# Query and key parts for the attention scores: two fp32r parts in row groups of TensorE instead of three bf16 parts

## The diff under test

q and k are split into two fp32r parts instead of three bf16 parts. ScalarE writes the high part straight from PSUM and squares from PSUM; VectorE makes the low part with one subtraction from PSUM, so the bank is held until that has been done. The score stack has 3 x 16 rows and the row of the shift, 49, in fp32r. The four heads lie in two pairs: one head of a pair from partition 0, the other from partition 64, so the two score matmuls of a pair use different row groups. A block of q loads takes 6 DMAs instead of 4, one of keys and values 5 instead of 7. The parts in DRAM are in 4-byte numbers. (The like edits in `row_max`, in the counts of semaphores and in the store of the shift are left out.)

```diff
@@ -49,8 +49,9 @@
 SUB = QT // P
 C = D // P
 HM = P // DK
-PARTS = 3
-ROWS = 6 * DK
+PARTS = 2
+ROWS = 3 * DK
+PAIR = P // 2
 VW = DK + 1
 SCALE = DK ** -0.5
 EPS = 1e-5
@@ -122,9 +123,9 @@
         self.unused, self.carried = self.sb("unused", [1, 192], F32), 0
         self.flag = self.sb("flag", [1, 2], I32)
 
-        self.qs = nc.dram_tensor("q_parts", [B, H, PARTS * DK, S], BF16).ap()
-        self.ks = nc.dram_tensor("k_parts", [B, H, PARTS * DK, S], BF16).ap()
-        self.ms = nc.dram_tensor("minus_shift", [B, H, S], BF16).ap()
+        self.qs = nc.dram_tensor("q_parts", [B, H, PARTS * DK, S], F32).ap()
+        self.ks = nc.dram_tensor("k_parts", [B, H, PARTS * DK, S], F32).ap()
+        self.ms = nc.dram_tensor("minus_shift", [B, H, S], F32).ap()
         self.vs = nc.dram_tensor("v_ones", [B, NG, NKB, P, G * VW], F32).ap()
 
     def sb(self, name, shape, dt, ctx=None):
@@ -225,22 +226,19 @@
         sem = lambda name: k.sem(f"{name}_{layer}")
         self.sums = sb("sums", [P, 32], BF16)
         self.bias = sb("bias", [P, 4], F32)
-        self.qf = sb("qf", [P, 4, QT], F32)
-        self.part = sb("part", [P, 4, PARTS, QT], BF16)
-        self.rest = sb("rest", [P, 2, QT], F32)
+        self.part = sb("part", [P, 4, PARTS, QT], F32R)
         self.sq = sb("sq", [P, 4, QT], BF16)
         self.v = sb("v", [P, SUB, H, VW], F32)
         self.qn = sb("qn", [40, S], F32)
         self.kn = sb("kn", [40, NT], F32)
         self.kmax = sb("kmax", [40, 1], F32)
-        self.mshift = sb("mshift", [40, S], BF16)
+        self.mshift = sb("mshift", [40, S], F32R)
         self.least = sb("least", [40, B], F32)
         self.least_row = sb("least_row", [1, B * H], F32)
         self.least1 = sb("least1", [1, 1], F32)
         self.consts, self.n_consts = sem("projection_consts"), 32 if layer == 2 else 16
         self.set = sem("ones_set")
         self.qk_ready = sem("qk_ready")
-        self.qk_copied = sem("qk_copied")
         self.part_ready = sem("part_ready")
         self.sq_ready = sem("sq_ready")
         self.split = sem("split")
@@ -268,7 +266,7 @@
 
         for n in range(4):
 
-            pe.wait_ge(self.qk_copied, at(r, 4 * NT, 4 * (t - 1) + n + 1))
+            pe.wait_ge(self.split, at(r, 4 * NT, 4 * (t - 1) + n + 1))
             if n == 2:
 
                 pe.wait_ge(self.norm_read, at(r, 2 * NT, 2 * t))
@@ -289,6 +287,7 @@
         nc, ps = self.k.nc, self.k.ps
 
         pe.wait_ge(self.sq_ready, at(r, 4 * NT, 4 * t + 4))
+        pe.wait_ge(self.split, at(r, 4 * NT, 4 * t + 4))
         for n in range(4):
             row = 32 * (n % 2)
             last = nc.tensor.matmul(ps[row:row + 32, 2 + n // 2, :], self.sums[:, :],
@@ -299,19 +298,14 @@
     def act_tiles(self, act, r, t):
         nc, ps = self.k.nc, self.k.ps
         for n in range(4):
-            qf = self.qf[:, n, :]
             act.wait_ge(self.qk_ready, at(r, 4 * NT, 4 * t + n + 1))
 
-            act.wait_ge(self.split, at(r, 12 * NT, 12 * (t - 1) + 3 * n + 1))
+            act.wait_ge(self.stored_part[n], at(r, 32 * NT, 32 * t))
             bias = self.bias[:, n:n + 1] if self.layer == 2 else 0.0
-            nc.scalar.activation(qf, ps[:, n, :], ACT.Identity, bias=bias).then_inc(self.qk_copied, 1)
-            act.wait_ge(self.qk_copied, at(r, 4 * NT, 4 * t + n + 1))
-
-            act.wait_ge(self.stored_part[n], at(r, 48 * NT, 48 * t))
-            nc.scalar.activation(self.part[:, n, 0, :], qf, ACT.Copy).then_inc(self.part_ready, 1)
+            nc.scalar.activation(self.part[:, n, 0, :], ps[:, n, :], ACT.Identity, bias=bias).then_inc(self.part_ready, 1)
             if n == 0:
                 act.wait_ge(self.norm_ready, at(r, NT, t))
-            nc.scalar.activation(self.sq[:, n, :], qf, ACT.Square).then_inc(self.sq_ready, 1)
+            nc.scalar.activation(self.sq[:, n, :], ps[:, n, :], ACT.Square, bias=bias).then_inc(self.sq_ready, 1)
 
     def act_v(self, act, r, t):
         nc, ps = self.k.nc, self.k.ps
@@ -334,18 +328,17 @@
 
     def dve_split(self, dve, r, t):
 
-        nc = self.k.nc
+        nc, ps = self.k.nc, self.k.ps
         for n in range(4):
-            rest = self.rest[:, n % 2, :]
-            step = lambda c: at(r, 12 * NT, 12 * t + 3 * n + c)
+            high = self.part[:, n, 0, :].bitcast(F32)
             dve.wait_ge(self.part_ready, at(r, 4 * NT, 4 * t + n + 1))
 
-            dve.wait_ge(self.split, step(-3))
-            nc.vector.tensor_tensor(rest, self.qf[:, n, :], self.part[:, n, 0, :], ALU.subtract).then_inc(self.split, 1)
-            dve.wait_ge(self.split, step(1))
-            nc.vector.tensor_copy(self.part[:, n, 1, :], rest).then_inc(self.split, 1)
-            dve.wait_ge(self.split, step(2))
-            nc.vector.tensor_tensor(self.part[:, n, 2, :], rest, self.part[:, n, 1, :], ALU.subtract).then_inc(self.split, 1)
+            dve.wait_ge(self.sq_ready, at(r, 4 * NT, 4 * t + n + 1))
+            if self.layer == 2:
+                nc.vector.scalar_tensor_tensor(self.part[:, n, 1, :], ps[:, n, :], self.bias[:, n:n + 1], high, ALU.add,
+                                               ALU.subtract).then_inc(self.split, 1)
+            else:
+                nc.vector.tensor_tensor(self.part[:, n, 1, :], ps[:, n, :], high, ALU.subtract).then_inc(self.split, 1)
 
     def dve_norms(self, dve, r, t):
         nc, ps = self.k.nc, self.k.ps
@@ -390,10 +383,10 @@
             dst = (k.qs, k.ks)[n // 2]
 
             alone(sp, k)
-            sp.wait_ge(self.split, at(r, 12 * NT, 12 * t + 3 * n + 3))
+            sp.wait_ge(self.split, at(r, 4 * NT, 4 * t + n + 1))
             for part in range(PARTS):
                 to = dst[bass.ds(r, 1), HM * (n % 2):HM * (n % 2) + HM, part * DK:(part + 1) * DK, t * QT:(t + 1) * QT]
-                sp.dma_start(to.rearrange("b h i s -> (b h) i s"), self.part[:, n, part, :]).then_inc(self.stored_part[n], 16)
+                sp.dma_start(to.rearrange("b h i s -> (b h) i s"), self.part[:, n, part, :].bitcast(F32)).then_inc(self.stored_part[n], 16)
 
     def sp_store_shift(self, sp, r):
         k = self.k
@@ -695,8 +683,8 @@
         sem = lambda name: k.sem(f"{name}_{layer}")
         if weights:
             weights.stage(ctx)
-        qst = sb("q_stack", [ROWS + 1, G, S], BF16)
-        kst = sb("k_stack", [ROWS + 1, G, S], BF16)
+        qst = sb("q_stack", [PAIR + ROWS + 1, G // 2, S], F32R)
+        kst = sb("k_stack", [PAIR + ROWS + 1, G // 2, S], F32R)
         vt = sb("v_keys", [P, NKB, G, VW], F32)
         prob = sb("prob", [P, NPR, 2, QT], F32)
         o_sb = sb("o_sb", [P, 2, QT], F32)
@@ -728,28 +716,31 @@
 
         def load_q(sp, r, t):
 
-            for row, n in ((0, 3), (3 * DK, 2), (5 * DK, 1)):
-                src = qs_f[bass.ds(r * G, G), 0:n * DK, t * QT:(t + 1) * QT].rearrange("h i s -> i h s")
-                sp.dma_start(qst[row:row + n * DK, :, t * QT:(t + 1) * QT], src).then_inc(q_loaded[t], 16)
-            src = ms_f[bass.ds(r * G, G), t * QT:(t + 1) * QT].rearrange("(o h) s -> o h s", o=1)
-            sp.dma_start(qst[ROWS:ROWS + 1, :, t * QT:(t + 1) * QT], src).then_inc(q_loaded[t], 16)
+            cols = slice(t * QT, (t + 1) * QT)
+            for e in range(2):
+                base = e * PAIR + 1
+                for row, n in ((0, 2), (2 * DK, 1)):
+                    src = qs_f[e, bass.ds(r, 1), 0:n * DK, :, cols].rearrange("o i p s -> (o i) p s")
+                    sp.dma_start(qst[base + row:base + row + n * DK, :, cols].bitcast(F32), src).then_inc(q_loaded[t], 16)
+                src = ms_f[e, bass.ds(r, 1), :, cols]
+                sp.dma_start(qst[base - 1:base, :, cols].bitcast(F32), src).then_inc(q_loaded[t], 16)
 
         def load_kv(sp, r, c):
 
-            row = 0
-            for part, n in ((0, 3), (1, 2), (2, 1)):
-                for _ in range(n):
-                    src = ks_f[bass.ds(r * G, G), part * DK:(part + 1) * DK, c * QT:(c + 1) * QT].rearrange("h i s -> i h s")
-                    sp.dma_start(kst[row:row + DK, :, c * QT:(c + 1) * QT], src).then_inc(kv_loaded[c], 16)
-                    row += DK
+            cols = slice(c * QT, (c + 1) * QT)
+            for e in range(2):
+                base = e * PAIR + 1
+                for row, n in ((0, 1), (DK, 2)):
+                    src = ks_f[e, bass.ds(r, 1), 0:n * DK, :, cols].rearrange("o i p s -> (o i) p s")
+                    sp.dma_start(kst[base + row:base + row + n * DK, :, cols].bitcast(F32), src).then_inc(kv_loaded[c], 16)
             src = vs_f[bass.ds(r, 1), c * SUB:(c + 1) * SUB, :, :].rearrange("b n p e -> p (b n) e")
             sp.dma_start(vt[:, c * SUB:(c + 1) * SUB, :, :].rearrange("p n j e -> p n (j e)"), src).then_inc(kv_loaded[c], 16)
 
-        qs_f = k.qs.rearrange("b h i s -> (b h) i s")
-        ks_f = k.ks.rearrange("b h i s -> (b h) i s")
-        ms_f = k.ms.rearrange("b h s -> (b h) s")
+        qs_f = k.qs.rearrange("b (g p e) i s -> e (b g) i p s", p=G // 2, e=2)
```

(59 more changed lines are left out.)

## What the kernel has to compute

```python
scores = jnp.einsum('bhqk,bhsk->bhqs', q, k) * scale
attn = jax.nn.softmax(jnp.where(causal, scores, -inf), axis=-1)
attn_out = jnp.einsum('bhqs,bhsk->bhqk', attn, v)
x = _layernorm(x + jnp.einsum('hdv,bhsv->bsd', o_w, attn_out))
...
attn = jax.nn.softmax(jnp.einsum('bqhd,bkhd->bhqk', q, k) / jnp.sqrt(hd), axis=-1)
attn_out = jnp.einsum('bhqk,bkhd->bqhd', attn, v)
gate = jax.nn.softmax(x @ W_gate + b_gate, axis=-1)
top_g, top_i = jax.lax.top_k(gate, TOP_K)
moe_out = sum over the chosen experts of top_g * (x @ W_expert + b_expert)
x = _layernorm(x + attn_out + moe_out)
```

## Baseline

| | us |
|---|---|
| time, median of 3 runs (lowest to highest) | 4203.15 (4202.99 to 4204.18) |
| span of the profiled execution | 4195.6 |
| TensorE busy | 3980.8 (95%) |
| ScalarE busy | 3381.8 (81%) |
| VectorE busy | 1240.5 (30%) |
| DMA over the span | 52 GB/s |

### Its profile

How to read it: one execution, slowest core, us unless ns; L and a number is a source line. 1 busy time by engine, 2 the same in 40 slices (tenths; PEclk the granted TensorE clock), 3 DMA queues, 4 the chain that set the end, 5 groups by cost and what they waited for, 6 DMA issues and landing times. The chain is left out here.

```text
span 4195.6 us, 75015 instructions
## 1 busy us (share of the span) xinstructions
PE 3980.8 (95%) x24512; PEld 1436.5 (34%) x24512; DVE 1240.5 (30%) x3092; ACT 3381.8 (81%) x3899; POOL 158.9 (4%) x172
## 2 busy tenths in 40 slices
PE   6769999999999799999989999999999999999998
PEld 5522222222222277777732222222222222222222
DVE  6742222222222288988820001100010000100001
ACT  5659999999999622322269999999999999999998
POOL 3320000000000000000000000000000000000000
PEclk9889999999999899999999999999999999999999
DMA  6762112121212022222211101111111111101110
GB/s 161 185 145 55 52 49 58 45 59 43 63 40 60 21 73 62 71 57 72 55 48 36 32 24 33 42 32 32 36 32 32 36 32 32 42 25 32 32 32 21
DMA packets 323819, 218.81 MB, mean 52 GB/s; under 512 B 159880, under 2 KB 316432, under 8 KB 323664
## 3 DMA queue, kind: packets, MB, share of 16 engines
q1 hardware_dynamic: 320528, 205.68, 18.9%
q0 software_dynamic: 3136, 11.54, 0.9%
HBM read 140.04 MB, written 77.07 MB: 52 GB/s over the span
## 5 line engine op out<-in xcount | busy, mean ns | idle before, releaser
L894 ACT ACTIVATE prob<-ps 128x1024 f32<-128x1024 f32 (+3 forms) x3328 | 3058.7, 974 | 158.2 <-PE ps L824 127.9
L824 PE MATMUL ps<-q_stack,k_stack 97*128 97x512 bf16 (+3 forms) x6656 | 1655.7, 370 | 46.7 <-DMA q_stack<-minus_shift 45.2
L838 PE MATMUL ps<-prob,v_keys 128*17 128x512 f32 (+2 forms) x13312 | 1673.4, 574 | 23.2 <-DVE prob L911 21.7
L824 PEld LDWEIGHTS ps<-q_stack,k_stack 97*128 97x128 bf16 x6656 | 511.9, 98 | 1669.1 <-ACT prob L894 1220.5
L955 DVE COPY o_sb<-ps 128x512 f32<-128x512 f32 x128 | 88.5, 691 | 1742.7 <-PE ps L838 1742.7
L838 PEld LDWEIGHTS ps<-prob,v_keys 128*17 128x17 f32 x13312 | 220.8, 95 | 691.4 <-ACT prob L894 498.5
L911 DVE TENSOR_TENSOR prob<-prob,mask 128x256 f32<-128x256 f32 x512 | 208.6, 428 | 567.6 <-ACT prob L894 555.1
L1378 DVE SCALAR_TENSOR_TENSOR x<-ps,comb,x 128x256 f32<-128x256 f32 x464 | 223.4, 482 | 29.5 <-PE ps L94 8.9
L94 PE MATMUL ps<-we_high,x1t_high 128*128 128x512 f32 x512 | 212.1, 414 | 9.8 <-DVE x L1378 8.4
L94 PE MATMUL ps<-we_low,x1t_high 128*128 128x512 f32 x512 | 205.3, 401 | 0.0
L1235 ACT ACTIVATE x1t_high<-ps 128x512 fp32r<-128x512 f32 x32 | 17.4, 594 | 218.6 <-PE ps L1122 218.6
(11 more groups left out here) (125 smaller groups left out, 2102.9 us busy)
## 6 DMA issues: line engine op xcount, KB each, us to landing
k_stack<-k_parts SPq DMA_DIRECT2D x768, 64.0 KB, 2.2
q_parts<-part SPq DMA_DIRECT2D x192, 128.0 KB
k_parts<-part SPq DMA_DIRECT2D x192, 128.0 KB
q_stack<-q_parts SPq DMA_DIRECT2D x128, 192.0 KB
v_ones<-v SPq DMA_DIRECT2D x128, 136.0 KB, 4.7
v_keys<-v_ones SPq DMA_DIRECT2D x128, 136.0 KB, 2.4
q_stack<-q_parts SPq DMA_DIRECT2D x128, 128.0 KB
xt_raw<-in_xt SPq DMA_DIRECT2D x16, 512.0 KB, 5.0
```

Of the source, the lines that this page charges most:

```text
L824: last = nc.tensor.matmul(ps[:, bank, w0:QT], kst[:, j, kb * P:(kb + 1) * P], qst[:, j, t * QT + w0:(t + 1) * QT], start=True, stop=True)
L838: last = nc.tensor.matmul(ps[32 * j:32 * j + VW, 6 + t % 2, w0:QT], vt[:, kb, j, :], prob[:, (2 * n + j // 2) % NPR, j % 2, w0:QT], start= ...
L894: nc.scalar.activation(prob[:, u % NPR, :, w0:QT], ps[:, sc:sc + 2, w0:QT], ACT.Exp, scale=SCALE).then_inc(probs_ready, 1)
```

## Measured

Run time went down by 4.4%.

| | before | after |
|---|---|---|
| time, median (lowest to highest), us | 4203.66 (4202.99 to 4204.90), 4 runs | 4017.61 (4014.22 to 4028.52), 4 runs |
| ratio to before, 95% interval | | 0.9562 [0.9548, 0.9575] |
| span of the profiled execution, us | 4195.6 | 4026.8 |
| projection: start to the first exp | 274.6 | 295.4 |
| first attention: first exp to the end of its last | 1154.1 | 1124.5 |

The kernel is 4.4% faster. The stages are cut from the two traces at the first and last exp of each attention; they give +20.8 - 29.6 - 14.1 - 145.9 = -168.8 us, the difference of the two spans. The profiled execution is the slowest of the four after the change, so the medians stand 186 us apart.

What follows compares the result with a forecast made beforehand. The prediction took ScalarE's exp to bound both attention stages, with TensorE close behind. It summed 4203 - 90 (attention) - 25 (projection) - 10 (middle stage) = 4078 us, with 8 chances in 10 between 4010 and 4150.

Steps and rivals of the forecast that it cites:

- That TensorE would get room: Attention: paired heads' score matmuls run at once, four take about 0.5 us instead of 1.04, some 0.5 us slack per block.
- ScalarE's exp bounds both attention stages, so only its waiting can come back, 90 us: Both attention stages: exps stay as they are; 90 us of their 127.9 us waiting for score matmuls comes back.
- The projection gives 25 us: Projection: fewer ScalarE and VectorE passes, partly overlapped, stored bytes up a third; 1.5 us for each of 16 blocks, 25 us.
- The middle stage: Between the two attentions: the same ScalarE and VectorE passes fall away, but TensorE bounds, so 10 us gained.
- The ways to end on the other side: Whole kernel: pairs that don't overlap leave about 4165 us; showing weight loads give about 4750 us; chance of slower 0.07.
- If the pairs don't overlap, about 4165 us is left: Attention: without overlap of a pair's score matmuls it gives nothing, and the kernel takes about 4165 us.
- about 4750 us: Attention: fp32r pairs run in turn, longer weight loads show, about 0.35 us on each of 1664 blocks; chance of slower 0.07.

## Looking back

### Why the prediction was right in its direction and range, and wrong in what bounded the kernel

The prediction was 4078 us, between 4010 and 4150; measured were 4017.61 us, near the lower end. The main cause is in attention: TensorE set the pace there before, 1.953 us for a block of 128 keys and four heads, and with two heads of a pair computed at once it needs 1.64 us, so that ScalarE's exps set the pace, at 1.833 us. The prediction is the sum of three terms. Attention gave 175.5 us in the traces instead of 90, the projection cost 20.8 us instead of giving 25, and the middle stage gave 14.1 us instead of 10. Two errors of opposite sign partly cancel, so it was luck in part that the time fell inside the range.

**That TensorE would get room: right, and this is the main cause.** The step was that two fp32r score matmuls in different row groups run at once, so that four scores fall from about 1 us to 0.5 us. Where the scores didn't wait, the four went from 0.967 to 0.66 us, and the two matmuls of a pair start 3 ns apart. With the second head's matmul left out of the changed kernel the group still took 0.66 us, so the second head is free. With both heads of a pair in one row group it took 1.124 us, each block 2.107 us and the second attention 2235.1 us, 190.6 us more than before the change. With the row groups kept and the parts in bf16 the second attention took 1893.0 us, 5.6 us less than with fp32r. The gain of the second attention is the row groups', and 0.5 us for four scores was too low for fp32r. The Trainium skill, "TensorE: Matmul & The Clock Gate", Part 3, has matmuls in different row groups running at the same time; this case's traces agree, with the 3 ns and the 0.66 us for one as for two.

**"ScalarE's exp bounds both attention stages, so only its waiting can come back, 90 us": wrong.** This is the step that failed. TensorE set the pace before, with 0.967 us for the scores and 0.986 us for the values, 1.953 us for a block, which is exactly the distance of the blocks. The prediction's own figures pointed there: 1.04 us for four scores and about as much for the values are more than two exps of 0.974 us. Taking half of the score matmuls out of the kernel before, and nothing else, brought the blocks to 1.833 us and the second attention from 2044.5 to 1895.5 us. The change did the same: 1.833 us and 1898.6 us. ScalarE's own pace is 1.833 / 2 = 0.917 us for an exp of 128x1024, seen in the four kernels in which TensorE needs 1.51 to 1.64 us for a block. Over the 1024 blocks of the second attention the 0.12 us make 123 us of its 145.9 us. The rest is time outside the even blocks, 44.6 us before and 21.6 us after; in 1200 us the exps waited 25.6 us for scores before and 9.7 us after. Over the whole kernel the exps waited for the scores 127.9 us before and 119.0 us after, so what came back was mostly not their recorded waiting but their distance: 1203 exps in 1200 us before, 1296 after.

**What misled.** The page gives the exps 3058.7 us busy and 974 ns each before, a mean over shapes, and I took that for their cost. But exps overlap. In the second attention, where all are of 128x1024, one lasted 1021 ns before the change and they started 0.920 and 1.033 us apart in turn, so every other one started before the one ahead had ended, and a late start under the end of the one ahead is counted as busy and not as idle. The alternation told it: in the kernels in which TensorE had room the starts lay 0.903 us apart almost throughout, and ends 0.917 us. The Trainium skill, "ScalarE: Activation LUTs", section "What ACT_TABLE_LOAD costs", gives an ACTIVATE with immediate operands 186 ns + 0.833 ns per element and an overlap of about 93 ns between two. That would be an estimate of 946 ns here, by that page; the 917 ns measured are less, and they decide.

**The first attention gained less than its share.** It went from 1154.1 to 1124.5 us. Of its 16 rounds most lasted 71.9 us before. After, the two that were wholly at the full clock lasted 67.6 and 67.7 us, the first 78.7 us and the other thirteen, with 3.4 to 10.2 us at half clock each, 69.1 to 71.4 us. Half clock was granted for 107.5 us of this stage, against 9.9 us before. Sixteen rounds of 67.7 us would be 1083 us, so the half clock costs an estimated 41 us. The bf16 form of the same matmuls had 64.2 us of half clock and took 1094.2 us, 30 us less; its rounds at the full clock lasted 66.7 and 66.8 us, the others mostly about 68.1 us. By the same estimate it lost 26 us, so about half of the 30 us is the clock. This is read from the rounds and no run held the clock fixed. Why it falls more often with fp32r scores is open.

**"The projection gives 25 us": wrong in sign.** It took 20.8 us more. The prediction counted passes of ScalarE and VectorE and named the third more bytes of the stores without a price; that price was the missing term. With the parts halved in size, by bf16, and the same passes and number of stores the projection took 229.7 us instead of 295.4 us. Of 160 us ScalarE waited 6.5 us for the stores of the parts before the change, 52.3 us after it, and 6.5 us with bf16. (Its waits for the stores of v, 52.5, 38.3 and 56.4 us in the same stretches, moved the other way and by less.) The stores of the parts write 192 x 128 KB = 24.6 MB in this stage before, 128 x 256 KB = 32.8 MB after and 16.4 MB in bf16. If time goes with the bytes (65.7 us for 16.4 MB), the 8.2 MB more of the change cost an estimated 33 us and the passes that it removed gave 12 us back; this split is an estimate, as no run changed the passes alone.

**The middle stage: close.** 10 us expected for the passes that fall away, 14.1 us measured. With the parts in bf16 the stage took 695.0 us, with fp32r 693.7 us, so the bytes of the stores don't show here; no run took the passes apart.

**The ways to end on the other side.** "If the pairs don't overlap, about 4165 us is left" was far off: with both heads of a pair in one row group the kernel took 4841.94 us. The other one, "about 4750 us" by weight loads that show, comes near, but by another sum. A block of the second attention grew by 0.154 us over the kernel before, not 0.35, and the first attention by 482.6 us. Its three rounds wholly at the full clock lasted 78.3 to 78.4 us, against 71.9 us, which makes about 100 us over 16 rounds; the rest, an estimated 380 us, goes with the half clock, granted for 877.1 us of that stage.

### What to carry to other kernels

Where two engines take turns, busy shares near 100% don't say which of them sets the pace: over 1200 us of the second attention TensorE was busy for 99.7% and ScalarE for 97.2% before, and 99.0% and 99.2% after, while TensorE needed only 1.64 us of each 1.833. Read the distances of the starts: exps that alternated between 0.920 and 1.033 us were paced by TensorE, and the shorter distance was near ScalarE's own 0.917 us. The cheapest proof is a run that takes a known part off one engine. When packing shortens the compute, look at what the new type does to the bytes of every store that feeds it: here the same layout in a 2-byte type was another 92 us faster, at the price of precision, and 65.7 us of it were in the projection, which writes the parts.

### What the runs showed of the hardware

- Two matmuls of 49 rows in the row groups from 0 and from 64, each writing its own bank, cost what one costs: 0.66 us for a group of four or of two in fp32r, 0.54 against 0.53 us for four in bf16 row groups and for two bf16 matmuls of 97 rows.
- An fp32r matmul of 512 columns behind another follows in 0.229 to 0.236 us, but the first of a group needs 0.336 us, where in bf16 it is 0.216 and 0.226 us. Its weight load lasts 183 ns, the bf16 one 98 ns.
- Removing work from TensorE made a kernel slower. The changed kernel without the second head's scores took 4132.67 us against 4017.61 us, with half clock granted for 288.6 us of its first attention against 107.5 us. Its one round there wholly at the full clock lasted 67.5 us, rounds with 20.5 us at half clock about 75.5 us. The kernel before without them had 73.6 us of half clock (9.9 us with them), and its rounds show the loss too, 66.7 us at the full clock and mostly 68.0 to 68.4 us otherwise, but it was still 54 us shorter in this stage. And in one row group the clock was 0.53 of full speed over 80 us in which TensorE was busy for all 80, mostly its lower level of 1.2 GHz. The Trainium skill, "TensorE: Matmul & The Clock Gate", Part 1, has the clock held back by default and released by activity; that stretch doesn't agree, if activity is taken as the busy time of the profile.
- The recorded duration of an exp of 128x1024 grows with the room that TensorE has, 1021 ns before, 1245 ns after the change and 1472 ns with half of the scores taken out of the kernel before, while the exps come faster. It is no measure of their cost.
